# A graph layer's adjacency transposed by the host, and its degrees summed on TensorE

### Which function is being tuned?

```python
degree = jnp.sum(adj_matrix, axis=-1)
d_inv_sqrt = jnp.power(degree, -0.5)
d_inv_sqrt = jnp.where(jnp.isinf(d_inv_sqrt), 0.0, d_inv_sqrt)
norm_adj = adj_matrix * d_inv_sqrt[:, :, None] * d_inv_sqrt[:, None, :]
transformed = jnp.einsum('bnf,of->bno', node_features, W) + b
output = jnp.einsum('bnm,bmo->bno', norm_adj, transformed)
return jax.nn.relu(output)
...
x = x + _L0_gnn_ref(_layernorm(x, axis=-1), adj, L0_gnn_W, L0_gnn_b)
x = x + _L0_ffn_ref(_layernorm(x, axis=-1), ...)
```

### What was edited?

The host hands over the adjacency with its last two axes swapped. The transposes and the copy to SBUF go; the loaded tile itself is the moving operand of the aggregation. The degree reduction on VectorE goes as well: TensorE multiplies the same tile, as weights, with a column of ones, into the bank where the transposes went. VectorE reads the degrees from that bank; it waits for them at the start of its step, and TensorE writes the bank again once the inverse square roots have been written. The adjacency's buffer is free for the next load when the aggregation has read it.

```diff
@@ SyncE
-                    ge(sp, z_ok, u - RING_A + 1)
-                    ge(sp, adjT_ps, u - RING_A + 1)
+                    ge(sp, agg_ps, u - RING_A + 1)
                     sp.dma_start(adj_in[:, r], pick(adj_u, u)).then_inc(adj_ld[r], 16)
@@ GpSimd, once
+            pool.memset(ones[:, :], 1.0).then_inc(ident_ok, 1)
@@ ScalarE
-                if t.active[0]:
-                    u, m, r = t.unit(0)
-                    ge(act, adjT_ps, u + 1)
-                    ge(act, agg_ps, u - 2)
-                    act.activation(adjT[:, r % 3], bank[r % 2][:, :], ACT.Copy).then_inc(adjT_ok, 1)
@@ TensorE
                 if t.active[0]:
                     u, m, r = t.unit(0)
+                    ge(pe, ident_ok, 3)
                     ge(pe, adj_ld[r], 16 * m + 16)
-                    ge(pe, adjT_ok, u - 1)
+                    ge(pe, dinv_ok, u - 1)
                     for c in range(GPU):
-                        last = pe.transpose(bank[r % 2][:, c * P:(c + 1) * P], adj_in[:, r, c], ident[:, :])
-                    last.then_inc(adjT_ps, 1)
+                        last = pe.matmul(bank[r % 2][:, c:c + 1], adj_in[:, r, c], ones[:, :], start=True, stop=True)
+                    last.then_inc(deg_ps, 1)
...
                     ge(pe, xd_ok, u + 1)
-                    ge(pe, adjT_ok, u + 1)
                     ge(pe, agg_ok, u)
                     for c in range(GPU):
                         last = pe.matmul(bank[2][:, c * P:(c + 1) * P], xd[:, r % 2, c],
-                                         adjT[:, r % 3, c * P:(c + 1) * P], start=True, stop=True)
+                                         adj_in[:, r, c], start=True, stop=True)
@@ VectorE
                 if norm1:
+                    ge(dve, deg_ps, u + 1)
                     ge(dve, x_ld[r], 16 * m + 16)
                     for c in range(GPU):
                         last = dve.bn_stats(stats1[:, r % 2, c], x_in[:, r, c])
...
                     ge(dve, stats_ok, u + 1)
+                    ge(dve, y_ok, u - 1)
                 if norm1:
-                    ge(dve, adj_ld[r], 16 * m + 16)
-                    dve.tensor_reduce(deg[:, r % 2], adj_in[:, r], AX.X, ALU.add)
-                if norm1:
+                    dve.tensor_scalar(z[:, r % 2, GPU:2 * GPU], bank[r % 2][:, 0:GPU], TINY, None, ALU.max)
...
                     ge(dve, mv_ok, u + 1)
-                    ge(dve, y_ok, u - 1)
...
-                        last = dve.tensor_scalar(z[:, r % 2, GPU:2 * GPU], deg[:, r % 2], TINY, None, ALU.max)
...
-                    dve.scalar_tensor_tensor(dinv[:, r1], deg[:, r1 % 2], 0.0, y[:, r1 % 2, GPU:2 * GPU],
+                    dve.scalar_tensor_tensor(dinv[:, r1], bank[r1 % 2][:, 0:GPU], 0.0, y[:, r1 % 2, GPU:2 * GPU],
@@ host
-    given = {"x": x, "adj": adj, ...
+    given = {"x": x, "adj": np.swapaxes(np.asarray(adj), 1, 2), ...
```

More of the change, by code:

```diff
@@ L142, in gnn_moe @@
         neg_half = sb("neg_half", [P, 4 * GPU])
+        ones = sb("ones", [P, 1])
         iota_e = sb("iota_e", [P, B, E], BF16)
@@ L187, in gnn_moe @@
             pair_rows = sb("pair_rows", [P, RING_A, GPU, 2 * D], where=a)
-            adjT = sb("adjT", [P, 3, UW], where=a)
             xd = sb("xd", [P, 2, GPU, P], where=a)
@@ L196, in gnn_moe @@
             mv2 = sb("mv2", [P, 2, GPU, 2], where=a)
-            deg = sb("deg", [P, 2, GPU], where=a)
             z = sb("z", [P, 2, 4 * GPU], where=a)
@@ L271, in gnn_moe @@
         prep_ps, prep_ok = sem("prep_ps"), sem("prep_ok")
-        (stats_ok, mv_ok, ve_ok, z_ok, y_ok, dinv_ok, xs_ok, xd_ok, adjT_ps, adjT_ok, agg_ps,
+        (stats_ok, mv_ok, ve_ok, z_ok, y_ok, dinv_ok, xs_ok, xd_ok, deg_ps, agg_ps,
          agg_ok, gnn_ps, relu_ok, x1_ok, nm2_ok, xn_ok, xn_act_ok, rt_ok, ratio_ok, xnT_ps,
          xnT_ok, lg_ps, lg_ok) = (sem("a_" + n) for n in (
-             "stats", "mv", "ve", "z", "y", "dinv", "xs", "xd", "adjT_ps", "adjT", "agg_ps", "agg",
+             "stats", "mv", "ve", "z", "y", "dinv", "xs", "xd", "deg_ps", "agg_ps", "agg",
              "gnn_ps", "relu", "x1", "nm2", "xn", "xn_act", "rt", "ratio", "xnT_ps", "xnT",
@@ L820, in step @@
                     if norm1:
-                        dve.tensor_scalar(z[:, r % 2, 0:GPU], mv1[:, r % 2, :, 1], EPS, None, ALU.add)
-                        last = dve.tensor_scalar(z[:, r % 2, GPU:2 * GPU], deg[:, r % 2], TINY, None, ALU.max)
+                        last = dve.tensor_scalar(z[:, r % 2, 0:GPU], mv1[:, r % 2, :, 1], EPS, None, ALU.add)
                     if norm2:
@@ L1062 @@
     nc = bacc.Bacc("TRN2", target_bir_lowering=False, num_devices=1)
-    given = {"x": x, "adj": adj, "gnn_w": L0_gnn_W, "gnn_b": L0_gnn_b, "wr": L0_ffn_Wr, "br": L0_ffn_br,
+    given = {"x": x, "adj": np.swapaxes(np.asarray(adj), 1, 2), "gnn_w": L0_gnn_W, "gnn_b": L0_gnn_b, "wr": L0_ffn_Wr, "br": L0_ffn_br,
              "ln_g": L0_ffn_ln_g, "ln_b": L0_ffn_ln_b, "w1": L0_ffn_W1, "b1": L0_ffn_b1,
```

### What does the profiler show before the change?

The page is one execution under the profiler, slowest core; times in us unless marked ns, Lnnn a source line. Parts: engine busy times, 40 slices in busy tenths (PEclk is TensorE's granted clock), DMA queues, the critical chain, the costliest instruction groups (busy, mean ns, idle before and its releaser), DMA issues. The chain is left out here.

```text
span 932.5 us, 25131 instructions
## 1 busy us (share of the span) xinstructions
PE 744.8 (80%) x6168; PEld 633.7 (68%) x6169; DVE 732.8 (79%) x2037; ACT 607.0 (65%) x1548; POOL 715.2 (77%) x654
## 2 busy tenths in 40 slices
PE   4777777731676999899898988699989989689994
PEld 4676777621225877788776777578877877578773
DVE  6897898799997878788787778478877878477884
ACT  5998999740784666676665666367656666366662
POOL 5887788849007688888888888868888888858884
PEclk9998999955557999999999999989999999989998
DMA  6576676900902122211212111211121121212210
GB/s 162 159 215 194 180 225 185 309 3 0 6 0 70 41 65 59 57 52 57 56 50 51 50 52 48 65 43 50 49 62 49 52 56 49 65 36 43 41 36 1
DMA packets 84472, 70.92 MB, mean 76 GB/s; under 512 B 25126, under 2 KB 74468, under 8 KB 84434
## 3 DMA queue, kind: packets, MB, share of 16 engines
q1 hardware_dynamic: 69202, 37.89, 17.9%
q0 software_dynamic: 14560, 32.48, 13.5%
q10 hardware_dynamic: 672, 0.10, 0.1%
HBM read 45.12 MB, written 28.84 MB: 79 GB/s over the span
## 5 line engine op out<-in xcount | busy, mean ns | idle before, releaser
L605 ACT ACTIVATE hid<-bank,biases 128x256 f32<-128x256 f32 x728 | 289.8, 476 | 118.0 <-PE bank L737 90.2
L454 POOL DMA_INDIRECT tile_row<-token_rows,get_idx x182 | 225.0, 1236 | 42.5 <-issue 27.8
L470 POOL DMA_INDIRECT out<-result,put_idx x182 | 218.2, 1199 | 45.4 <-issue 41.1
L735 PE MATMUL bank<-xh,w_s 128*128 128x256 f16 x728 | 201.8, 277 | 41.1 <-issue 20.9
L1025 DVE TENSOR_TENSOR hid_l<-hid,hid_h 128x1024 f16<-128x1024 f32 x182 | 223.0, 1225 | 6.3
L1023 DVE CAST hid_h<-hid 128x1024 f16<-128x1024 f32 x182 | 128.2, 705 | 123.3 <-ACT hid L605 83.8
L749 PE MATMUL bank<-hid_h,w_s 128*128 128x256 f16 x728 | 199.9, 275 | 2.5 <-issue 1.9
L736 PE MATMUL bank<-xl,w_s 128*128 128x256 f16 x728 | 201.5, 277 | 0.0
L751 PE MATMUL bank<-hid_h,w_s 128*128 128x256 f16 x728 | 199.8, 274 | 2.1 <-issue 2.0
L750 PE MATMUL bank<-hid_l,w_s 128*128 128x256 f16 x728 | 199.8, 275 | 2.0 <-issue 2.0
L737 PE MATMUL bank<-xh,w_s 128*128 128x256 f16 x728 | 201.4, 277 | 0.0
(11 more groups left out here) (179 smaller groups left out, 1278.9 us busy)
## 6 DMA issues: line engine op xcount, KB each, us to landing
token_rows<-pair_rows SPq DMA_DIRECT2D x32, 512.0 KB, 4.1
x_in<-in_x SPq DMA_DIRECT2D x32, 256.0 KB, 3.8
adj_in<-in_adj SPq DMA_DIRECT2D x32, 256.0 KB, 4.2
tile_row<-token_rows,get_idx POOLq DMA_INDIRECT x182
out<-result,put_idx POOLq DMA_INDIRECT x182
w_f<-in_w SPq DMA_DIRECT2D x2, 1024.0 KB, 7.7
token_rows<-wab SPq DMA_DIRECT2D x1, 128.0 KB, 24.5
gnn_w_in<-in_gnn_w ACTq DMA_DIRECT2D x1, 64.0 KB, 3.1
```

What stands on the lines that cost most here:

```text
L454: pool.indirect_dma_start(tile_row[:, r1, sub, :], None, rows[:, :], bass.IndirectOffsetOnAxis(ap=get_idx[:, r1, sub:sub + 1].bitcast(U32) ...
L470: pool.indirect_dma_start(out_rows, bass.IndirectOffsetOnAxis(ap=put_idx[:, r6, sub:sub + 1].bitcast(U32), axis=0), result[:, r6, sub, :], ...
L605: last = act.activation(hid[:, n, j], bank[2 * n + j // 2][:, j % 2 * TW:(j % 2 + 1) * TW], ACT.Gelu, bias=bias_of[:, bass.ds(e + j, 1)], ...
L735: pe.matmul(o, high, xh[:, r % 2], start=True, stop=False)
```

### How fast was the old version?

| | |
|---|---|
| Time, median of 3 | 946.86 us (944.4 to 954.46) |
| Span of the profiled execution | 932.5 us |
| Graph layer in it | about 8 to 190 us |
| ScalarE busy in 120 to 150 us | 29.71 of 30 us |
| VectorE busy in the same stretch | 28.00 us |
| GpSimd busy in the same stretch | 25.67 us |
| TensorE busy in the same stretch, granted clock | 22.67 us, 1.00 |
| Granted clock from 30 to 120 us | 0.94 |
| Mean of one degree reduction on VectorE, 30 to 170 us | 686 ns |
| Mean of one ScalarE copy of the transposed adjacency | 603 ns |
| TensorE idle until an adjacency landed, 30 to 170 us | 26.3 us, 21 times |

### Faster or slower?

Slower: a run takes 2.4% more time than it did.

The changed kernel took 968.9 us (median of 4 runs, 965.04 to 976.15) against 947.55 us for the one before: a ratio of 1.0237, 95% interval 1.0161 to 1.0313, so some 21 us slower. It is slower beyond the noise, but the interval leaves open whether by 2%. The profiled execution spans 965.3 us. Every ratio in this document leaves out executions that took over 1.5% longer than the fastest of their kernel (five of the 25 of the kernel before in the first four experiments, two of ten with both edits of order, and one of 1606.95 us, unexplained, of the kernel before with its store later), while the medians are over all executions.

What follows compares the result with a forecast made beforehand. ScalarE and a two-unit loop through SyncE's program order were taken to bound the graph layer at 4.8 us a unit; 0.45 us more by 32 units is 14, less 3, so 946.9 + 11 = 958 us, range 944 to 972.

Steps and rivals of the forecast that it cites:

- ScalarE's saved copy would bring nothing: Graph layer: dropping the transposed adjacency's copy frees 0.60 us of ScalarE a unit, but the loop through SyncE sets the pace.
- The steady loop: Graph layer, two units through SyncE's program order: 4.9 + 5.6 is 10.5 us, 5.25 a unit against 4.8.
- The first part: Graph layer, from TensorE's degree products through VectorE's statistics to its normalisation's end: 4.9 us, where 4.0 was read before.
- The second part: Graph layer, from the normalisation's end through store and load to TensorE's use of the next adjacency: 5.6 us, kept unchanged.
- old pace of 4.8 us: Graph layer before the change: about 4.8 us a unit at whole clock, from ScalarE and the SyncE loop alike.
- multiplied by all 32 units: Whole graph layer: 0.45 us more a unit, by 32 units, gives 14 us.
- The deduction of 3 us for transfers that would land sooner: Graph layer loads: transfers with more room between them land a little sooner, 3 us off the total.
- That VectorE's normalisation would end the chain: End of the graph layer loop's 4.9 us: VectorE's normalisation ends after ScalarE's shorter chain, and the store waits for both.
- The way to a faster kernel that the forecast named: Graph layer: the 5.6 us shrink by over 1.5, ScalarE paces at 4.5 us a unit, 937 us; chance of faster 0.12.

Runs made afterwards that it cites:

- the first four experiments: Changed kernel with VectorE's wait moved, 957.25 us; kernel before with an early wait, 961.36; store one step later on the changed kernel, 943.58, and on the one before, 940.53.
- both edits of order: Changed kernel with VectorE's degree wait just ahead of the first reader and the small transposes behind the second unit's products: 956.29 us, ratio 1.0043.

### Why was the prediction right in its direction and short in its size?

The forecast was 958 us, from 944 to 972; the kernel takes 968.9 us, 21 us more than before instead of 11.

**The cause of the loss.** It is VectorE's wait for the degree products at the start of its step, inside a loop that SyncE's program order closes. SyncE stores a unit's rows ahead of the loads for two units later, so the next adjacency waits until the rows are normalised, and the normalisation waits for VectorE's statistics, which now wait for TensorE's products with the adjacency before. Three measurements show it. With such a wait alone, for the transposes, added to the kernel before, it took 961.36 us, a ratio of 1.0131 (1.0064 to 1.0199), without any of the new work. With the wait moved behind the statistics, the changed kernel took 957.25 us, 12 us less. With the store one step later in SyncE's program, and all else as changed, it took 943.58 us, 25 us less, and was a little faster than the kernel before (0.9948, 0.9905 to 0.9991). The 9 us over the kernel before that stay with the wait moved go with the late start and TensorE's longer work, and no run parts the two.

**That ScalarE's saved copy would bring nothing: right.** The forecast gave no gain to the copy of the transposed adjacency that ScalarE no longer makes. It took 0.60 us a unit on an engine that was busy for 29.71 of 30 us, and the kernel got slower all the same. ScalarE's busy time fell to 25.19 us of the same 30, and its idle time went to waits for TensorE (11.2 us for the second product of the layer, 6.4 us for the aggregation, from 30 to 170 us) and for VectorE (5.1 us).

**The steady loop: the right loop, and a growth of the right size partly by luck.** The forecast put the loop of two units at 4.9 us from the products to the end of the normalisations, plus 5.6 us from there to the next adjacency, 0.45 us more a unit than before. Store to store grew by 0.49 us in the mean, from 5.15 to 5.64. The first part measured 5.1 us in the median, from 4.0, so it was read well. The second part was forecast to stay as it was, and rose from 5.8 to 6.3 us. The medians of both parts together grew by 1.6 us for two units, and the median of store to store by 0.74 us, from 4.81 to 5.55. The mean grew by less because the kernel before already had three stretches of 7.2 us at a lower clock, which the forecast's old pace of 4.8 us left out. Why the second part grew is not shown. TensorE reached the products after their adjacency had landed more often: it waited for an adjacency 13 times in place of 21 between 30 and 170 us. The forecast also multiplied by all 32 units, where only 24 stretches belong to the steady part: they give 11.9 us and not 14, and the other units belong to a start and an end that had no term of their own.

**The deduction of 3 us for transfers that would land sooner: wrong.** An adjacency's load took 4.2 us from issue to landing before and after (the medians from 40 to 150 us), though the DMA engines moved 188 GB/s in place of 201. No run shows such a gain, and the term should have been nothing.

**The start of the pipeline: the step that was missing.** The first store leaves 7.2 us later, and the forecast had no term for it; 7.2 + 11.9 + 2.9 at the end is the 22.0 us by which the routing begins later. Before, VectorE began its statistics at 5.61 us, as soon as the first features had landed. Now it begins at 12.14 us, behind TensorE's transposes of the small parameters, which wait for the last small load until 9.72 us, and behind the products. But the late statistics alone are not the reason. With the wait moved behind them they began at 5.66 us, and the first store still left at 36.58 us, against 30.64 before. What stays late is what needs the degrees, which now come from TensorE: VectorE made the first unit's scale factors at 9.98 us before, at 15.84 in the changed kernel and at 14.05 with the wait moved. And TensorE is short of time there: from 15 to 25 us it was busy for 9.03 of 10 us in the changed kernel, with matmuls that took up to twice their later time, and for 7.76 us before. With the small transposes moved behind two units' products as well as the wait moved, the products began at 5.68 us, TensorE was busy for all of these 10 us, and the first store left at 33.33 us. How much time would come back with a better start is open. With the small transposes moved alone the kernel took 965.18 us, and its interval overlaps that of the changed kernel. Beside the moved wait the same edit gave a ratio of 1.0043 (1.0000 to 1.0085) against 1.0100 (1.0063 to 1.0137), which overlap too.

**That VectorE's normalisation would end the chain: off in detail.** The forecast ran the loop's first part to the end of the half of the rows that VectorE normalises. That ends at 134.29 us in the step read, and ScalarE's half at 134.48. ScalarE's waits for a value which VectorE makes just ahead of its own, so the chain is the one that was named, through its other branch.

**The way to a faster kernel that the forecast named** was that the time from the normalisations' end to the next adjacency would shrink by over 1.5 us, and ScalarE would set a pace of 4.5 us a unit. That time did not shrink in the changed kernel but grew by 0.5 us. It became harmless only when the store was moved one step later, and then the pace was 4.82 us a unit, not 4.5.

**The clock.** The granted clock averaged 0.90 from 40 to 160 us after the change and 0.97 before, so TensorE ran at 1.2 instead of 2.4 GHz for a larger part of the time. The main cause holds without it. In the stretches from one unit's store to the next in which the granted clock was 1.00, a unit took 4.85 us before, 5.48 with the early wait alone, 5.36 in the changed kernel, 4.96 with the wait moved and 4.74 with the store later. Against these means the stretches at a lower clock took 7.1 us more in sum before (3 of 24) and 6.7 us more after (10 of 24), so in this reckoning the clock adds nothing to the growth of 11.9 us. Nor is it shown whether it fell because of the waits or made them longer. The two levels can be seen in the same eight matmuls of the router's product: they took 1.04 us at 128.34 in the kernel before, at a granted clock of 1.00, and 1.88 us at 132.69 after, at one of 0.50. The Trainium skill (TensorE: Matmul & The Clock Gate, "What's actually happening") says that an idle TensorE drops to 1.2 GHz and a busy one goes up to 2.4. The trace agrees with the two levels.

```profile
128.34 1.04 PE L670 MATMUL bank<-wr_sb,xnT 128*128 128x104 f32 x8
...
132.69 1.88 PE L648 MATMUL bank<-wr_sb,xnT 128*128 128x104 f32 x8
```

### What carries over to other kernels?

Ahead of any count of engine time, follow the program order of the queue that issues the transfers: a store of fresh rows that stands ahead of loads makes a loop over several engines, and a wait put into it can be paid in every unit, however idle the engine that waits; here one such wait cost 13 us, and moving the store gave back 25. A wait belongs at the first instruction that reads the value, not at the head of the step; here that was worth 12 us. A change that makes one engine depend on another for the first time also moves the start of the pipeline, so the first unit needs a term of its own.

### What was not expected of the hardware?

Early in the changed kernel TensorE's matmuls take twice their later time although the granted clock of that stretch reads 1.00. These are rows of its timeline, 12 to 36 us, and two of its stretches of 5 us:

```profile
17.81 2.07 PE L640 MATMUL bank<-adj_in,xd 128*128 128x128 f32 x8
...
27.34 1.16 PE L640 MATMUL bank<-adj_in,xd 128*128 128x128 f32 x8
```

```profile
15.00:20.00 5.00, 4.03 (x18) 3.93 (x18) 2.71 (x23) 1.73 (x5) 2.69 (x3) 1.00 0.00 0
20.00:25.00 5.00, 5.00 (x26) 5.00 (x25) 1.86 (x14) 3.19 (x9) 2.92 (x3) 1.00 0.01 2
```

The same product took 1.16 us at 13.92 us in the kernel before. It differs between executions too: in the kernel before with only its store later, whose work is the same up to there, it took 2.08 us at 13.83. So in the first 25 us the durations have to be read, not the clock's column. The slow matmuls go with the late start, but no run parts their share of it.

The four products with one column of ones took TensorE as long as products with 128 columns: 1.05 us for eight matmuls at 129.37 us, against 1.06 for the aggregation at 125.66. The eight weight loads took 0.97 us in both, so with the whole adjacency as weights and a single moving column the loading is nearly all of the cost.
